# State-space layer: delayed convolution taps read a padded copy of the input, and the softplus steps are regrouped

**Profile.** How to read it: one execution, slowest core, us unless ns; L and a number is a source line. 1 busy time by engine, 2 the same in 40 slices (tenths; PEclk the granted TensorE clock), 3 DMA queues, 4 the chain that set the end, 5 groups by cost and what they waited for, 6 DMA issues and landing times.

```text
span 455.6 us, 6949 instructions; the slowest of 8 cores (452.7 to 455.6 us)
## 1 busy us (share of the span) xinstructions
PE 420.1 (92%) x2383; PEld 319.4 (70%) x2383; DVE 371.9 (82%) x757; ACT 231.8 (51%) x417; POOL 204.3 (45%) x190
## 2 busy tenths in 40 slices
PE   9998999899999998999999998788888999998893
PEld 7876767768888998978888863223246888886673
DVE  4988598778988775379999758999977999968895
ACT  2461576234344442566888557566544777632210
POOL 2866045244444441514566522788842366440101
PEclk9999999999999999999999999979999999997999
DMA  5840200060000000126350041000002221000000
GB/s 156 267 145 2 92 1 1 1 200 1 1 0 1 3 1 0 47 94 153 112 165 2 0 156 32 0 0 0 1 2 93 72 97 47 1 3 2 1 1 23
DMA packets 11495, 22.53 MB, mean 49 GB/s; under 512 B 3266, under 2 KB 5924, under 8 KB 11396
## 3 DMA queue, kind: packets, MB, share of 16 engines
q1 hardware_dynamic: 10644, 19.16, 13.2%
q0 software_dynamic: 672, 2.79, 2.4%
q10 hardware_dynamic: 144, 0.15, 0.1%
HBM read 21.82 MB, written 0.26 MB: 48 GB/s over the span
## 4 chain that ended last, share of the span: by engine, by line
PE 63%; DVE 21%; issue 5%; POOL 4%; ACT 4%; POOLq 1%; DVEq 0%; ACTq 0%
PE bank L1701 6%; PE bank L65 6%; PE bank L66 5%; PE bank L69 5%; PE bank L1067 4%; PE bank L1071 4%; PE bank L1068 4%; DVE m_h L2231 4%; PE bank L349 4%; PE bank L614 3%; POOL m_hc L2027 3%; PE bank L2164 2%; PE bank L1660 2%; ACT bank L2066 2%; PE bank L1734 2%
## 5 line engine op out<-in xcount | busy, mean ns | idle before, releaser
L1324 DVE TENSOR_TENSOR f_hl<-bank,f_hh 128x512 fp32r<-128x512 f32 x92 | 63.0, 689 | 2.5 <-DVE f_acc L1286 0.2
L955 POOL TENSOR_TENSOR f_w_l<-f_w_in,f_w_h 128x1024 fp32r<-128x1024 f32 (+1 forms) x19 | 41.2, 2168 | 46.2 <-ACT f_w_h L981 34.4
L349 PE MATMUL bank<-still 128*128 128x256 bf16 x380 | 51.2, 286 | 1.7 <-POOL still L389 1.1
L1315 DVE CAST f_hh<-bank 128x512 fp32r<-128x512 f32 x66 | 45.5, 689 | 3.9 <-ACT bank L1011 2.6
L2164 PE MATMUL bank<-m_hc,idF 128*128 128x512 f32 x64 | 37.3, 680 | 9.3 <-POOL m_hc L2027 9.2
L1531 POOL TENSOR_TENSOR a_up_in<-a_up_in 128x256 f32<-128x256 f32 x32 | 24.0, 762 | 46.9 <-DVE a_up_in L1810 46.8
L349 PEld LDWEIGHTS bank<-still 128*128 128x128 bf16 x380 | 37.4, 103 | 10.6 <-issue 3.1
L2027 POOL TENSOR_TENSOR m_hc<-m_h,m_cs 128x512 f32<-128x512 f32 x31 | 39.2, 1270 | 10.7 <-DVE m_h L2231 9.6
L968 POOL TENSOR_TENSOR f_acc<-f_acc,f_tmp 128x512 f32<-128x512 f32 x20 | 25.9, 1294 | 38.9 <-DVE f_tmp L1286 38.9
L1011 ACT ACTIVATE bank<-bank 128x512 f32<-128x512 f32 x52 | 30.3, 584 | 21.1 <-PE bank L1071 21.0
L2231 DVE TENSOR_TENSOR_SCAN m_h<-bank,m_dbu 128x512 f32<-128x512 f32 x32 | 38.8, 1216 | 0.0
(11 more groups left out here) (398 smaller groups left out, 1089.3 us busy)
## 6 DMA issues: line engine op xcount, KB each, us to landing
f_w_in<-in_f_w SPq DMA_DIRECT2D x19, 512.0 KB, 5.0
a_up_in<-in_a_up SPq DMA_DIRECT2D x5, 512.0 KB, 7.2
f_w_in<-in_f_w SPq DMA_DIRECT2D x8, 256.0 KB, 4.1
f_sel<-in_f_sel POOLq DMA_DIRECT2D x3, 512.0 KB, 9.0
m_sel<-in_m_sel POOLq DMA_DIRECT2D x1, 1024.0 KB, 10.3
a_fw_in<-in_f_w SPq DMA_DIRECT2D x1, 576.0 KB, 5.8
a_cs<-in_a_cs SPq DMA_DIRECT2D x2, 256.0 KB, 7.5
a_wout<-in_a_wout SPq DMA_DIRECT2D x1, 512.0 KB, 10.6
```

Of the source, the lines that this page charges most:

```text
L349: self.nc.tensor.matmul(bank[:, 0:T], self.still[:, 0:P], self.still[:], start=True, stop=True)
L955: pool.tensor_tensor(w_l[:, e % WR, :], w_in[:, e % RAW, :], w_h[:, e % WR, :].bitcast(F32), ALU.subtract).then_inc(w_low, 1)
L1315: v.tensor_copy(hh[:, k % HR, :], hidden).then_inc(h_high, 1)
L1324: v.tensor_tensor(hl[:, k % HR, :], hidden, hh[:, k % HR, :].bitcast(F32), ALU.subtract).then_inc(h_split, 1)
```

**Old kernel.**

| quantity | value |
| --- | --- |
| time before, median of 3 runs | 458.8 us (458.68 to 459.16) |
| profiled execution, its own time | 457.63 us |
| its span in the profile, slowest core | 455.6 us (cores 452.7 to 455.6) |
| TensorE matmul busy | 420.1 us, 92% |
| VectorE busy | 371.9 us, 82% |
| ScalarE busy | 231.8 us, 51% |
| GpSimd busy | 204.3 us, 45% |
| loop stretch 285 to 340 us, 55 us long | VectorE 52.31, TensorE 46.27, GpSimd 42.19, ScalarE 31.25 us busy |

**Computes.**

```python
def _L2_attn_ref(hidden_states, in_proj_w, conv_w, conv_b, x_proj_w, dt_proj_w, dt_proj_b, A_log, D, out_proj_w):
    D_MODEL, D_STATE, D_CONV, EXPAND = (128, 16, 4, 2)
    ...
        xz = jnp.einsum('bld,ed->bel', hidden_states, in_proj_w)
        x, z = (xz[:, :D_INNER, :], xz[:, D_INNER:, :])
        x_pad = jnp.pad(x, ((0, 0), (0, 0), (D_CONV - 1, 0)))
        xc = sum((conv_w[None, :, k, None] * x_pad[:, :, k:k + L] for k in range(D_CONV)))
        x = silu(xc + conv_b[None, :, None])
        xt = jnp.swapaxes(x, 1, 2)
        x_dbl = jnp.einsum('bld,ed->ble', xt, x_proj_w)
        ...
        delta = jax.nn.softplus(jnp.einsum('blr,dr->bld', dt_lo, dt_proj_w) + dt_proj_b)
        A = -jnp.exp(A_log.astype(jnp.float32))

        def step(h, inp):
            d_t, B_t, C_t, x_t = inp
            dA = jnp.exp(d_t[..., None] * A)
            h = dA * h + (d_t * x_t)[..., None] * B_t[:, None, :]
            y = jnp.einsum('bdn,bn->bd', h, C_t)
            return (h, y)
        ...
        y = jnp.swapaxes(ys, 0, 1) + D * xt
        y = y * silu(jnp.swapaxes(z, 1, 2))
        return jnp.einsum('bld,md->blm', y, out_proj_w)
```

**Change tried.** Two things are changed. The delayed products of the first half no longer read shifted windows of `XH` and `XL` plus two products on edge tiles of four columns each; ScalarE copies `XH` and `XL`, one sequence at a time, into tiles with four zero columns in front of each sequence, and each of the three delays is one full product of 512 columns on them. TensorE waits for all four copies before the first delayed product. And in the softplus VectorE no longer forms (one - 1 - en) first and then max(raw, 0) minus it; it forms max(raw, 0) + en, which needs only the exponential, then one - 1 - that sum, and takes this from the logarithm. The number of VectorE operations is the same.

```diff
--- before.py
+++ after.py
@@ -1907,7 +1907,8 @@
         tap_row = sb("tap_row", [P, KCONV * P])
         bias_in, bias, ones = sb("bias_in", [64, NCH * P]), sb("bias", [64, NCH * P], F32R), sb("ones", [64, NTOK], F32R)
         wp = sb("wp", [P, NCH, NCH * P])
-        edge_h, edge_l = sb("edge_h", [P, S, 2], F32R), sb("edge_l", [P, S, 2], F32R)
+        LEAD = 4
+        late_h, late_l = sb("late_h", [P, S, LEAD + T], F32R), sb("late_l", [P, S, LEAD + T], F32R)
         sel = sb("sel", [64, 2 * NST * P], F32R)
         cw, cvec, a_log, am = sb("cw", [P, NCH, KCONV]), sb("cvec", [P, NCH, 2]), sb("a_log", [P, NCH, NST]), sb("a", [P, NCH, NST])
         w_loaded, loaded, sel_loaded, w_high = (sem("weights_loaded"), sem("constants_loaded"), sem("selectors_loaded"),
@@ -1964,8 +1965,9 @@
         def tail_scalar(act):
             act.wait_ge(wp_ps, 1)
             act.activation(wp[:].rearrange("p k o -> p (k o)"), ps[bWP][:], ACT.Copy).then_inc(wp_kept, 1)
-            for edge in (edge_h, edge_l):
-                act.activation(edge[:, :, 0], self.mhalf[:, 0:S], ACT.Copy, scale=0.0)
+            for late in (late_h, late_l):
+                for s in range(S):
+                    act.activation(late[:, s, 0:LEAD], self.mhalf[:, 0:LEAD], ACT.Copy, scale=0.0)
 
         nothing = Engines(idle, idle, idle, idle, idle)
         setup = (Engines(setup_sync, setup_gpsimd, setup_scalar, idle, idle),
@@ -1997,7 +1999,7 @@
 
                 return t.rearrange("p (s t) -> p s t", s=S)[:, :, 1:]
 
-            edges_kept = sem("first_tokens_kept")
+            late_h_kept, late_l_kept = sem("delayed_high"), sem("delayed_low")
             x_ps, conv_ps, z_ps = sem("second_x_ready"), sem("first_conv_ready"), sem("z_ready")
             z_kept, sz_done, conv_done, xt_done = sem("z_kept"), sem("z_silu"), sem("second_conv_done"), sem("x_silu")
             dbl_ps, bc_kept, bc_low, dp_ps = sem("bc_ready"), sem("bc_high"), sem("bc_low"), sem("dt_ready")
@@ -2030,10 +2032,13 @@
                     tail[s].pool(pool)
 
             def scalar(act, ahead):
-                act.activation(edge_h[:, :, 1], self.XH[:, 0:NTOK:T].bitcast(F32), ACT.Copy)
+                for s in range(S):
+                    act.activation(late_h[:, s, LEAD:], self.XH[:, s * T:(s + 1) * T].bitcast(F32),
+                                   ACT.Copy).then_inc(late_h_kept, 1)
                 for s in range(S):
                     act.wait_ge(given.tail[s].xl_kept, 1)
-                act.activation(edge_l[:, :, 1], self.XL[:, 0:NTOK:T].bitcast(F32), ACT.Copy).then_inc(edges_kept, 1)
+                    act.activation(late_l[:, s, LEAD:], self.XL[:, s * T:(s + 1) * T].bitcast(F32),
+                                   ACT.Copy).then_inc(late_l_kept, 1)
                 for c in range(NCH):
                     act.activation(diag[:, c, :], self.idF[:], ACT.Copy, scale=cvec[:, c, 1:2]).then_inc(diag_done, 1)
                 act.wait_ge(conv_ps, 1)
@@ -2090,25 +2095,20 @@
                 def z_product(c):
                     in_product(bZ[c], KCONV + 1 + c).then_inc(z_ps, 1)
 
-                def conv_product(cols, back, xh, xl, **group):
+                def delayed_product(back):
+
                     s = slice(back * P, (back + 1) * P)
-                    out = ps[bX[0]][:].rearrange("p (s t) -> p s t", s=S)[:, :, cols]
-                    return mm3(nc, out, wh[:, s], wl[:, s], xh, xl, **group)
-
-                def delayed_product(back):
-
-                    odd = back % 2
-                    xh, xl = (t.rearrange("p (s t) -> p s t", s=S)[:, :, odd:T - back] for t in (self.XH[:], self.XL[:]))
-                    conv_product(slice(back + odd, T), back, xh, xl, start=False, stop=False)
+                    xh, xl = late_h[:, :, LEAD - back:LEAD - back + T], late_l[:, :, LEAD - back:LEAD - back + T]
+                    out = ps[bX[0]][:].rearrange("p (s t) -> p s t", s=S)
+                    return mm3(nc, out, wh[:, s], wl[:, s], xh, xl, start=False, stop=(back == KCONV - 1))
 
                 given.pe_high(pe)
                 in_product(bX[1], KCONV, low_ready=lambda: given.pe_low(pe)).then_inc(x_ps, 1)
                 mm3(nc, ps[bX[0]][:], wh[:, 0:P], wl[:, 0:P], self.XH[:], self.XL[:], stop=False)
+                pe.wait_ge(late_h_kept, S)
+                pe.wait_ge(late_l_kept, S)
                 for back in range(1, KCONV):
-                    delayed_product(back)
-                pe.wait_ge(edges_kept, 1)
-                for back in (1, 3):
-                    m = conv_product(slice(back - 1, back + 1), back, edge_h[:], edge_l[:], start=False, stop=(back == 3))
+                    m = delayed_product(back)
                 m.then_inc(conv_ps, 1)
                 pe.sem_inc(entered, 1)
                 ahead(pe)
@@ -2193,18 +2193,19 @@
                 m.then_inc(conv_done, 1)
                 for k in range(NCH):
 
-                    dve.wait_ge(one_done, k + 1)
-                    v.scalar_tensor_tensor(one[:, k, :], one[:, k, :], 1.0, en[:, k, :], ALU.subtract,
-                                           ALU.subtract).then_inc(lost_done, 1)
+                    dve.wait_ge(en_done, k + 1)
+                    v.scalar_tensor_tensor(rl[:, k, :], ps[bDP[k]][:], 0.0, en[:, k, :], ALU.max, ALU.add).then_inc(rl_done, 1)
+                    v.memset(dA[k][:, 0:NB:T], 0.0)
                     if k == 1:
                         dve.wait_ge(bc_kept, 1)
                         v.tensor_tensor(bc[32:64, :], ps[bDBL][32:64, :], bc[32:64, :].bitcast(F32), ALU.subtract).then_inc(bc_low, 1)
+                    dve.wait_ge(rl_done, k + 1)
+                    dve.wait_ge(one_done, k + 1)
+                    v.scalar_tensor_tensor(rl[:, k, :], one[:, k, :], 1.0, rl[:, k, :], ALU.subtract,
+                                           ALU.subtract).then_inc(lost_done, 1)
                     dve.wait_ge(lost_done, k + 1)
-                    v.scalar_tensor_tensor(rl[:, k, :], ps[bDP[k]][:], 0.0, one[:, k, :], ALU.max, ALU.subtract).then_inc(rl_done, 1)
-                    dve.wait_ge(rl_done, k + 1)
-                    v.memset(dA[k][:, 0:NB:T], 0.0)
                     dve.wait_ge(lw_done, k + 1)
-                    v.tensor_tensor(delta[:, k, :], rl[:, k, :], lw[:, k, :], ALU.add).then_inc(delta_done, 1)
+                    v.tensor_tensor(delta[:, k, :], lw[:, k, :], rl[:, k, :], ALU.subtract).then_inc(delta_done, 1)
                     if k == 0:
                         dve.wait_ge(delta_done, 1)
                         v.tensor_tensor(dx[:, 0, :], delta[:, 0, :], xt[:, 0, :], ALU.mult).then_inc(dx_done, 1)
```

**Outcome.** The edit cost 1.6% of the run time.

The changed kernel takes 466.45 us (median of five executions, 464.54 to 467.69), the kernel before 458.8 us. The ratio is 1.0157, 95% interval 1.0117 to 1.0198: 1.6% slower. Of the five executions of the kernel before, four took 458.64 to 459.16 us and one 496.3 us; no clocks are on record for them. The numbers can't be understood without the granted TensorE clock of each core: in all five executions of the changed kernel one or two neighbouring pairs of cores had a mean clock of 0.92 to 0.93 where the others had 0.98 to 0.99, and the slowest core was always one of these. In the execution that was traced, these pairs ran nearly 160 us at 0.81 of full speed.

What follows compares the result with a forecast made beforehand. Latency from input to first scan was taken to bound the head, with VectorE nearly always busy in the loop behind. Gains of 0.4 and 0.7 us, 1.1 of 458.8, gave 457.7 us, range 457.0 to 458.5.

Steps and rivals of the forecast that it cites:

- a longer wait for the copies: Slower case, in the head: TensorE loses over 0.6 us waiting for ScalarE's copies, and ScalarE holds the first scans; slower 0.07.
- a worse clock in the loop: Slower case, in the loop behind the head: added to the copies' wait, it would give 459.8 us; slower 0.07.
- Taps: Head, before SiLU: edge matmuls' 0.6 us goes, TensorE stalls 0.1 to 0.4 us for copies; net gain 0.2 to 0.45, likeliest 0.4.
- Softplus: Head, VectorE: first operation starts at the exponential, so the series up to the second half's step sizes ends 0.7 us earlier.
- Sum: Whole kernel: 0.4 us from the taps plus 0.7 us from the softplus, 1.1 us of 458.8, giving 457.7 us.
- nothing behind the head takes the gain back: Behind the head: nothing later seems to absorb the 1.1 us, since VectorE comes first in the loop.

**Why the prediction was wrong.**

**The main cause of the measured outcome is the granted clock of TensorE, and not the work that the change adds or removes.** In the comparison, the changed kernel took 466.45 us against 458.8 us, and all five of its executions had one or two pairs of neighbouring cores at a mean clock of 0.92 to 0.93; in the traced one they ran nearly 160 us at 0.81 of full speed. The four cores of the profiled execution that kept their clock ended at 452.5 to 454.1 us, the four others at 462.0 to 464.2 us. From 340 to 400 us, in a stage full of matmuls, a core at 0.78 got 236 of them done and one at 0.97 got 268. The unchanged kernel does the same when this befalls it: in a later comparison it took 467.55 us (7 executions, all with such pairs), in another one 466.8 us (8 of 11 with such pairs). In a trace of the unchanged kernel a core at 0.81 did 328 matmuls between 190 and 265 us where a core at full clock did 372, and entered the head of the state-space layer 8 us late. With the taps alone and with the softplus alone the times were 466.78 and 467.49 us beside 467.55 us for the kernel before: leaving out either part of the change does not take the loss away, and leaving out both does not either.

**The step that failed: the clock of the kernel before was carried over as if it belonged to the kernel.** The prediction took everything outside the head as unchanged, gave the path by which the time could rise as a longer wait for the copies and a worse clock in the loop (459.8 us), and so ended its range at 458.5 us. A clock of 0.81 over nearly 160 us was in none of its cases: the clock outside the head was a term put at nothing without a reason, and it measured 8 to 12 us on the cores that it befell. A lower clock in the loop was the wrong place as well: there VectorE sets the pace, and the loop took 54.3 us at 0.81 as at 1.00. The cost came in the matmul-bound layers behind or ahead of it. How often the clock falls was different each time: in the first comparison four of the five executions of the kernel before took 458.64 to 459.16 us; then it befell seven of seven; then, on the same chip 14 minutes later, 1 of 41, with short falls in the traces; then 15 of 19.

**Taps: forecast 0.2 to 0.45 us, likeliest 0.4, of gain; measured 0.42.** The stretch from the first input product to SiLU fell from 4.33 to 3.91 us, with the taps alone as well as with the whole change. The six small edge products had held SiLU back by 0.6 us. Some 0.15 us of that was given back where TensorE stops for ScalarE's copies: the first product on them starts 0.30 us after the last undelayed one, and the second 0.31 us after the first, where each had been 0.23. The stop is short as the copies overlap (two in 0.73 us, two in 0.71 us).

**Softplus: forecast 0.7 us, measured 0.48. This term was mis-sized.** VectorE did start at the exponential and not at one plus it. But its operations then followed one another with less overlap. The step size of the second half came 0.61 us earlier, counted from SiLU (9.12 instead of 9.73 us), and VectorE's first product with the broadcast of B started 0.73 us behind that instead of 0.60. Why these two overlap less was not tested. At a clock of 0.81 the gain is zero: the stretch took 11.45 us with the new softplus and 11.46 us with the old, since VectorE then waits for TensorE's broadcast (0.39 us in the trace, against no wait with the old one).

**Sum: forecast 1.1 us; the head gave 0.89 us** (15.38 to 14.49 us) at full clock and 0.65 us at 0.81. In the one repeat where no lasting fall disturbed most executions, the changed kernel took 462.98 us against 463.74 us, a ratio of 0.9987 with an interval of 0.9969 to 1.0004. The interval holds both no change and the forecast 0.24%, so the total can't tell them apart; the kernel before against itself gave 1.0004 (0.9986 to 1.0023). The direction of the forecast was thus that of the head but not that of the measured time. That nothing behind the head takes the gain back holds in the traces: the loop has the same lengths in both kernels, 54.31 us, or up to 55.37 us where a stretch at half clock (0.50) falls into it, and that difference alone is larger than the gain. From the loop's end to the end of the span, the cores that kept their clock took 119.0 to 120.8 us in the kernel before and 119.5 to 120.7 us in the changed one.

**What stays open.** Whether the change makes the lasting fall more likely. The counts lean that way each time and do not settle it: 5 of 5 executions against at most one of five in the first comparison, 3 of 13 against 1 of 41 and 5 of 6 against 15 of 19 in the repeats, while on another occasion the kernel before had it in seven of seven without the change. What sets the fall off, and why its rate moved so, no run shows. In the one trace of the first comparison the fall came at 273 us, just behind the changed taps, while TensorE, ScalarE and VectorE were all busy in the softplus; in the later traces that have a lasting fall, of either kernel, it came at about 201 us. One trace does not make it a cause. Six small products of four columns behind the taps were added to see whether they keep the clock up: 458.27 us at first, but 464.3 us against 463.74 us of the kernel before in the repeat, where all kernels had the same short falls, so no effect is shown.

**What to carry to other kernels.**

Before a difference of a per cent on all eight cores is laid to a change, compare the granted clock of each core and the spans of the cores that kept it, and time the kernel before again, more than once; here the unchanged kernel moved from 458.8 to 467.55 us from one comparison to the next. For a gain below a microsecond, measure the stretch that was changed, from anchor to anchor, on every core: the head's 0.89 us was the same on all undisturbed cores to some hundredths, where the total could not tell it from zero. And ask of a shorter chain which engine ends it at another clock: the VectorE gain was there only while TensorE was fast enough.

**What the runs showed of the hardware.**

- A third clock level: beside full (2.4 GHz) and half (1.2 GHz, rows with 0.50), stretches at 0.81, nearly 160 us long in some executions and 4 to 34 us in others. At it the full products started 0.26 us apart instead of 0.23, and in stretches full of matmuls 236 were done instead of 268, and 328 instead of 372: each time some 0.88 of the rate, less of a loss than the clock's 0.81. The Trainium skill, page "TensorE: Matmul & The Clock Gate", Part 1, section "Seeing it yourself", tells of a peak-current limiter at 13/16 (81.2%) once three cores of a die run dense matmuls; the level agrees with the 0.81 here. It says that the limiter takes the whole die. That differs from what was measured: in the changed kernel cores 0 and 1 were at it while 2 and 3 of their die had 1.00, and the same held for 4 and 5 beside 6 and 7. It came by pairs of cores.
- In the changed kernel the clocks of cores 0, 1, 4 and 5 fell within half a microsecond of each other by each core's own span (272.9 to 273.4 us). TensorE had been nearly full ahead of it (21.88 of 22 us busy from 240 to 262 us on core 4, 21.56 of 23 us from there to 285 us). The lasting falls of the later traces came at about 201 us and lasted as long.
